# Expert feed-forward of a 7x7 attention layer: the waits of the scatter-add and the place of the output bias

**Profiler page.** One profiled execution on the slowest core, in us unless ns is written; L12 is line 12 of the kernel. 1 busy time (PEld: TensorE's weight loads), 2 busy tenths in 40 slices (PEclk: granted clock), 3 DMA queues, 4 the chain that ended last, 5 costly groups with the idle time before them and its releaser, 6 DMA issues. The chain is left out here.

```text
span 2334.3 us, 61845 instructions
## 1 busy us (share of the span) xinstructions
PE 1912.6 (82%) x14136; PEld 1757.4 (75%) x14137; DVE 1618.5 (69%) x5371; ACT 1197.5 (51%) x3854; POOL 1145.8 (49%) x1459
## 2 busy tenths in 40 slices
PE   2878999989998998998998738888887877788875
PEld 2878888888888888898888736766666666676664
DVE  2567988888899889888999665555555555555553
ACT  1445666566666666665666444444444444444442
POOL 0335666565665656665656434444344434444433
PEclk8788999999999999999999669999999999999998
DMA  2786666666666666677666243333333333333332
GB/s 82 134 139 120 132 131 128 123 126 126 128 132 134 127 124 134 128 127 128 128 133 133 77 158 57 59 59 59 60 58 58 60 58 58 60 58 59 59 61 40
DMA packets 220469, 230.90 MB, mean 99 GB/s; under 512 B 23704, under 2 KB 210265, under 8 KB 220016
## 3 DMA queue, kind: packets, MB, share of 16 engines
q1 hardware_dynamic: 180288, 176.22, 37.5%
q0 software_dynamic: 40128, 54.06, 15.1%
HBM read 148.69 MB, written 82.75 MB: 99 GB/s over the span
## 5 line engine op out<-in xcount | busy, mean ns | idle before, releaser
L1305 POOL DMA_INDIRECT out<-f_y,f_id x204 | 322.5, 1581 | 563.6 <-DMA out<-f_y,f_id 507.7
L625 PE MATMUL ps_o<-pT,v_win 100*128 100x64 f32 x3136 | 419.7, 282 | 35.0 <-DMA v_win<-v_pad 32.4
L625 PEld LDWEIGHTS ps_o<-pT,v_win 100*128 100x128 f32 x3136 | 400.0, 202 | 54.4 <-issue 32.3
L1231 POOL TENSOR_TENSOR s_sb<-s_sb,rs 128x300 f32<-128x300 f32 x336 | 195.4, 582 | 474.9 <-DVE rs L1002 472.6
L1161 ACT ACTIVATE s_sb<-s_sb,mx 128x100 f32<-128x100 f32 x784 | 289.2, 370 | 116.9 <-DVE mx L992 112.6
L982 DVE SCALAR_TENSOR_TENSOR s_sb<-ps_s,mask_sb 64x200 f32<-64x200 f32 (+1 forms) x672 | 267.7, 398 | 64.7 <-PE ps_s L597 51.3
L597 PE MATMUL ps_s<-k_pad,q_bd 128*128 (+1 forms) x1568 | 277.0, 305 | 0.6 <-DVE s_sb L982 0.6
L1191 ACT CAST f_hh<-pf_t 128x512 fp32r<-128x512 f32 x204 | 119.5, 586 | 278.8 <-PE pf_t L739 278.8
L1270 POOL DMA_INDIRECT slots<-xn,pos x224 | 222.3, 993 | 65.9 <-issue 58.6
L764 PE MATMUL pf_y<-w_hi,f_hh 128*128 x816 | 248.7, 305 | 0.2 <-issue 0.2
L750 PE MATMUL pf_x<-id_sb,f_x 128*128 128x128 f32 x408 | 88.4, 299 | 189.7 <-DMA f_x<-slots 189.6
(11 more groups left out here) (141 smaller groups left out, 5237.0 us busy)
## 6 DMA issues: line engine op xcount, KB each, us to landing
v_win<-v_pad SPq DMA_DIRECT2D x560, 140.0 KB
f_x<-slots SPq DMA_DIRECT2D x204, 136.0 KB, 2.1
x_in<-in_x SPq DMA_DIRECT2D x56, 224.0 KB, 13.2
v_pad<-v_sb SPq DMA_DIRECT2D x224, 56.0 KB
x_res<-in_x SPq DMA_DIRECT2D x56, 224.0 KB, 10.4
out<-x_sb SPq DMA_DIRECT2D x56, 224.0 KB, 10.3
w_first<-in_W SPq DMA_DIRECT2D x8, 512.0 KB, 11.2
w_next<-in_W SPq DMA_DIRECT2D x8, 512.0 KB, 5.6
```

Of the source, the lines that this page charges most:

```text
L625: mm = pe.matmul(dst, v_win[0:KK, b.parity, 2 * (U0[kb // G] + u) + t, P * g:P * g + P], pT[0:KK, kb % 2, u, HG * QQ * t:HG * QQ * (t + 1) ...
L1231: pool.tensor_tensor(s_sb[:, kb, 0:n, :], s_sb[:, kb, 0:n, :], rs[:, kb, 0:n].unsqueeze(2).broadcast_to([P, n, KK]), ALU.mult).then_inc(pr ...
L1305: pool.indirect_dma_start(out, bass.IndirectOffsetOnAxis(ap=f_id[:, b.slot(4), :], axis=0), f_y[:, b.slot(4), :], None, compute_op=ALU.add ...
```

**Old kernel.**

| | before |
|---|---|
| median of 3 runs | 2329.29 us (2323.87 to 2335.61) |
| span of the profiled execution | 2334.3 us |
| TensorE matmul busy | 1912.6 us, 82% |
| TensorE weight load busy | 1757.4 us, 75% |
| VectorE busy | 1618.5 us, 69% |
| ScalarE busy | 1197.5 us, 51% |
| GpSimd busy | 1145.8 us, 49% |
| chain that ended last: transfer `out<-f_y,f_id` | 33% of the span |
| first slices of the expert stage | from about 1376 us |

**Reference program.**

```python
x = x + neighbourhood_attention(ln_c(x), ...)       # 4 x 56 x 56 x 256, window 7 x 7, 8 heads
t = x.reshape(12544, 256)
# _L0_ffn_ref(ln_t(t), ...)
logits = xf @ gate_w + gate_b                        # 8 experts
probs = softmax(logits)
top2_vals, top2_idx = top_k(probs, 2)
cw = zeros((N, 8)).at[arange(N)[:, None], top2_idx].add(top2_vals)
for w1, bb1, w2, bb2, we in experts:                 # 256 -> 512 -> 256
    h = gelu(xf @ w1 + bb1)
    y = h @ w2 + bb2
    acc = acc + we[:, None] * y
t = t + acc
```

**Patch.** The output bias is added by VectorE out of PSUM, and ScalarE scales the sum afterwards; the copy of the bias row is gone. The copy of the gate weight goes from GpSimd to VectorE. The counter of landed scatter-adds becomes two, one for even and one for odd tiles. A tile's scatter-add waits by a constant schedule for the tile two before it, and for the tile just before it by a count that a third row of the table holds: that count includes the tile before only where the tile is the first of its expert or lies behind the last expert.

```diff
+            dve.wait_ge(table_steps, link(dve.tensor_scalar(t_st[:], t_st[:], 0.0, None, ALU.is_equal)))
+            dve.wait_ge(table_steps, link(dve.scalar_tensor_tensor(out=t_st[:], in0=t_ex[:], scalar=float(E), in1=t_st[:],
+                                                           op0=ALU.is_ge, op1=ALU.max)))
+            link(dve.scalar_tensor_tensor(out=table[:, 2, :], in0=t_st[:], scalar=16.0, in1=lnd_sb[:], op0=ALU.mult, op1=ALU.add))
...
 SyncE, before the load of a tile's slots
-                    for count in due(slot_numbers_kept, n.lin(2, -6), sp):
+                    for count in due(slot_weights_kept, n.lin(1, -3), sp):
+                        sp.wait_ge(slot_weights_kept, count)
+                    for count in due(slot_numbers_kept, n.lin(1, -3), sp):
                         sp.wait_ge(slot_numbers_kept, count)
...
 TensorE, before the output of tile b
-                    for count in due(expert_out_weighted, b.lin(1, -1)):
-                        pe.wait_ge(expert_out_weighted, count)
+                    for count in due(expert_out_biased, b.lin(1, -1)):
+                        pe.wait_ge(expert_out_biased, count)
...
 VectorE
-            begin, fetch, expert_of = experts(mybir.EngineType.DVE, 1, 1)
+            begin, fetch, expert_of = experts(mybir.EngineType.DVE, -1, 1)
...
-                    dve.tensor_copy(f_b[:, n.slot(4), :], bias).then_inc(output_biases_kept, 1)
+                    mine = bass.AP(f_x[:].tensor, e + (n.slot(4) * ROW + C), [[4 * ROW, P], [1, 1]])
+                    dve.tensor_copy(f_cw[:, n.slot(4), :], mine).then_inc(slot_weights_kept, 1)
...
-                    dve.scalar_tensor_tensor(out=f_y[:, b.slot(4), :], in0=f_b[:, b.slot(4), :], scalar=f_cw[:, b.slot(4), :],
-                                             in1=f_t[:, b.parity, :], op0=ALU.mult, op1=ALU.add).then_inc(expert_out_biased, 1)
+                    dve.tensor_tensor(f_t[:, b.parity, :], pf_y[b.parity][:], bias, ALU.add).then_inc(expert_out_biased, 1)
...
 ScalarE
-                    act.activation(f_t[:, b.parity, :], pf_y[b.parity][:], ACT.Copy, scale=f_cw[:, b.slot(4), :]).then_inc(expert_out_weighted, 1)
+                    for count in due(expert_out_added[b.parity], b.turn(16, -0)):
+                        act.wait_ge(expert_out_added[b.parity], count)
+                    act.activation(f_y[:, b.slot(4), :], f_t[:, b.parity, :], ACT.Copy, scale=f_cw[:, b.slot(4), :]).then_inc(expert_out_weighted, 1)
...
 GpSimd
-                    pool.tensor_copy(f_cw[:, n.slot(4), :], mine).then_inc(slot_numbers_kept, 1)
                     pool.tensor_copy(f_id[:, n.slot(4), :], f_x[:, n.slot(4), C + E:C + E + 1]).then_inc(slot_numbers_kept, 1)
...
-                    for count in due(expert_out_added, b.lin(16), pool):
-                        pool.wait_ge(expert_out_added, count)
+                    for count in due(expert_out_added[b.parity], b.turn(16, 16), pool):
+                        pool.wait_ge(expert_out_added[b.parity], count)
+                    pool.wait_ge(expert_out_added[(b.c + 1) % 2], pool.lower_val(landed[i.static, i.c]))
+                    pool.wait_ge(zeros_made, 1)
                     pool.indirect_dma_start(out, bass.IndirectOffsetOnAxis(ap=f_id[:, b.slot(4), :], axis=0),
-                                            f_y[:, b.slot(4), :], None, compute_op=ALU.add).then_inc(expert_out_added, 16)
+                                            f_y[:, b.slot(4), :], None, compute_op=ALU.add).then_inc(expert_out_added[b.parity], 16)
```

More of the change, by code:

```diff
@@ L87, in build @@
 def build(nc, x, wqT, wkT, wvT, woT, bq, bk, bv, bo, gate_w, gate_b, mask, own, ident, expert_no, first_slot, dummy, lower,
-          numbers, tile_no, W1, b1, W2, b2, out):
+          numbers, tile_no, landed_before, W1, b1, W2, b2, out):
     NIMG, H, W, C = x.shape
@@ L128, in build @@
         HC = HID // P
-        table = sb("table", [1, 2, NU], mybir.dt.int32)
+        table = sb("table", [1, 3, NU], mybir.dt.int32)
         base_sb = sb("base_sb", [P, 1, E])
@@ L133, in build @@
         tno_sb = sb("tno_sb", [1, NU])
+        lnd_sb = sb("lnd_sb", [1, NU])
         slot_base = sb("slot_base", [P, 2, E])
         id_sb = sb("id_sb", [P, P])
+        clear_sb = sb("clear_sb", [P, C])
         none_sb = sb("none_sb", [1, E])
@@ L240, in build @@
         f_xl = keep_sb("f_xl", [P, 2, G, P], F32R)
-        f_b = keep_sb("f_b", [P, 4, C])
-        with nc.sbuf_tensor("w_next", [P, 2, WE], F32) as w_next:
+        with nc.sbuf_tensor("beside_sums", [P, C, 4], F32), nc.sbuf_tensor("w_next", [P, 2, WE], F32) as w_next:
             pass
@@ L334, in build @@
         slots_loaded = [sem(f"slots_loaded{p}", 16 * NU // 4) for p in range(4)]
-        slot_numbers_kept = sem("slot_numbers_kept", 2 * NU)
+        slot_weights_kept = sem("slot_weights_kept", NU)
+        slot_numbers_kept = sem("slot_numbers_kept", NU)
         slots_turned = sem("slots_turned", NU)
@@ L345, in build @@
         expert_out_made = sem("expert_out_made", NU)
-        output_biases_kept = sem("output_biases_kept", NU)
         expert_out_weighted = sem("expert_out_weighted", NU)
         expert_out_biased = sem("expert_out_biased", NU)
-        expert_out_added = sem("expert_out_added", 16 * NU)
+        expert_out_added = [sem(f"expert_out_added{p}", 16 + 16 * NU // 2) for p in range(2)]
         def due(s, value, alone=None):
@@ L374, in run @@
                 body(Band(0, c, total, unroll))
-        TAB_STEPS = 15
+        TAB_STEPS = 18
         TILES = {"total": NU, "lead": 4, "after": 1, "unroll": 12}
@@ L424, in _ @@
             sp.dma_start(tno_sb[:], bass.AP(tile_no.tensor, 0, [[NU, 1], [1, NU]])).then_inc(weights_loaded, 16)
+            sp.dma_start(lnd_sb[:], bass.AP(landed_before.tensor, 0, [[NU, 1], [1, NU]])).then_inc(weights_loaded, 16)
             sp.dma_start(num_sb[:], numbers).then_inc(weights_loaded, 16)
@@ L459, in body @@
                                      zero_sb[0:PW, :]).then_inc(v_pads_stored, 16)
-                    sp.dma_start(out[NTOK:NTOK + P], zero_sb[:, 0:C]).then_inc(dummy_rows_stored, 16)
                     sp.dma_start(slots[E * NS:E * NS + P], dummy).then_inc(dummy_rows_stored, 16)
@@ L527, in _ @@
                 load_expert(e)
-            sp.wait_ge(dummy_rows_stored, 16 * (2 + E))
+            sp.wait_ge(dummy_rows_stored, 16 * (1 + E))
             sp.wait_ge(table_steps, TAB_STEPS)
@@ L543, in _ @@
             run(sp, ffn, **TILES)
-            sp.wait_ge(expert_out_added, 16 * NU)
+            for p in range(2):
+                sp.wait_ge(expert_out_added[p], totals[id(expert_out_added[p])])
         @block.tensor
         def _(pe):
-            for count in due(weights_loaded, 16 * 19):
+            for count in due(weights_loaded, 16 * 20):
                 pe.wait_ge(weights_loaded, count)
@@ L787, in _ @@
             dve.memset(zero_sb[:], 0.0).then_inc(zeros_made, 1)
+            dve.memset(clear_sb[:], 0.0).then_inc(key_pad_rows_cleared, 1)
             dve.memset(none_sb[:], 0.0).then_inc(key_pad_rows_cleared, 1)
@@ L797, in _ @@
                     dve.memset(bass.AP(kt, at, [[G * KFLAT, P], [1, HALO * PW]]), 0.0).then_inc(key_pad_rows_cleared, 1)
-            for count in due(key_pad_rows_cleared, G * 2 + 4):
+            for count in due(key_pad_rows_cleared, G * 2 + 5):
                 dve.wait_ge(key_pad_rows_cleared, count)
             dve.memset(bass.AP(kt, 0, [[G * KFLAT, P], [KFLAT, G], [PW, KROWS + 1], [1, HALO]]), 0.0).then_inc(buffers_cleared, 1)
-            for count in due(weights_loaded, 16 * 19):
+            for count in due(weights_loaded, 16 * 20):
                 dve.wait_ge(weights_loaded, count)
@@ L1050, in _ @@
             dve.wait_ge(table_steps, TAB_STEPS)
-            begin, fetch, expert_of = experts(mybir.EngineType.DVE, 1, 1)
+            begin, fetch, expert_of = experts(mybir.EngineType.DVE, -1, 1)
             def ffn(i):
                 begin(i)
+                if i.c % 12 != 11:
+                    fetch(i, 2)
                 n = i.at(1)
@@ L1064, in ffn @@
                     dve.tensor_tensor(f_h[:, n.parity, :], pf_h[n.parity][:], bias, ALU.add).then_inc(hidden_biased, 1)
-                    bias = bass.AP(b2_sb[:].tensor, e * C, [[E * C, P], [1, C]])
-                    for count in due(expert_out_biased, n.lin(1, -3), dve):
-                        dve.wait_ge(expert_out_biased, count)
-                    dve.tensor_copy(f_b[:, n.slot(4), :], bias).then_inc(output_biases_kept, 1)
+                    for count in due(slots_loaded[n.slot(4)], n.turn(16, 16, ring=4), dve):
+                        dve.wait_ge(slots_loaded[n.slot(4)], count)
+                    for count in due(expert_out_weighted, n.lin(1, -3), dve):
+                        dve.wait_ge(expert_out_weighted, count)
+                    mine = bass.AP(f_x[:].tensor, e + (n.slot(4) * ROW + C), [[4 * ROW, P], [1, 1]])
```

(54 more changed lines are left out.)

**After the run.** Faster: a run takes 8.2% less time than it did.

| | before | after |
|---|---|---|
| median | 2326.58 us (2318.06 to 2335.61) | 2135.72 us (2122.77 to 2150.62) |
| ratio to before, 95% interval | | 0.9178 (0.913 to 0.9227) |
| span of the profiled execution | 2334.3 us | 2121.0 us |
| TensorE matmul busy | 82% | 88% |
| last step of the attention stage, start | 1340.3 us | 1351.2 us |

The change makes the kernel 191 us faster. The forecast was 130 us and 2199 us, with 2160 us as its low end: right in direction and about what paced the old kernel, too cautious in size.

A forecast was written before the change was run, and what follows sets the result against it. Serial scatter-adds were taken to bound the expert stage, with TensorE next: 159 us gained, less 10 us for borders, 8 us for table loads and 11 us for clock, leaves 130 us; 2329 - 130 is about 2199 us, range 2160 to 2260 us.

The forecast's parts named there:

- the serial scatter-add paced the loads and TensorE: Expert stage: scatter-adds start 4.53 us apart, GpSimd empties loads behind them, and TensorE waits 33.7 of 200 us for slots.
- TensorE would be next: Expert stage: with two scatter-adds overlapping at 2.3 us a tile, TensorE becomes the limit at 3.87 us a tile.
- The way to a slower kernel: Expert stage: overlapping scatter-adds stay at 4.6 us, GpSimd's register wait adds 60 us; about 2390 us, slower's chance 0.03.
- The 0.3 us a tile: GpSimd before each scatter-add, in the slower case: the added register wait costs this much, 60 us in all.
- TensorE's next pace of 3.87 us a tile: Expert stage: 200 us less 33.7 us of waiting, over 43 tiles; 0.78 us saved on each of 204 tiles, 159 us.
- 11 us for a lower clock: Taken off the gain: a busier TensorE is granted less clock, 1 to 2% of the remaining 790 us.
- 10 us for expert borders and unused tiles: Taken off the gain: seven expert borders and the unused tiles at the end stay serial, an estimated 10 us.
- 8 us for the table entries that VectorE loads at each loop edge: Taken off the gain: three table entries loaded by VectorE, perhaps 0.5 us at each of 16 edges.

**Why the prediction was right about the cause and too small in size.**

**The main cause.** The old kernel let a tile's scatter-add start only when the one before had landed: 3.8 us of transfer and 0.75 us until GpSimd started the next, 4.61 us a tile with the loop's edges, 204 times. The change starts it beside the one before. With everything else of the change left in, and only the count in the table set so that every tile waits for its predecessor, the kernel took 2378.3 us, against 2138.5 us for the changed kernel on the same chip: the overlap is worth 240 us. With the overlap alone put into the old kernel it took 2145.5 us, with scatter-adds 3.51 us apart against 3.50 us. So the moved bias and the moved gate-weight copy brought 3 us in the expert stage, and in the whole kernel nothing that stands out of a spread of some 20 us.

**That the serial scatter-add paced the loads and TensorE, and that TensorE would be next: right.** After the change TensorE no longer waits for slots and is busy 199.46 of 200 us. With 8 of the 12 output matmuls of each tile left out the kernel took 2065.5 us, 73 us less, so TensorE was indeed the limit. The way to a slower kernel, that two scatter-adds in flight each land so much later that the pace stays at 4.6 us, didn't occur: the pace fell to 3.50 us. The 0.3 us a tile that it put on the added wait against a register was too much as well: with one scatter-add at a time the stretch from a landing to the next start grew by 0.10 us, from 0.75 to 0.85 us.

**TensorE's next pace of 3.87 us a tile: the step that failed.** It is 3.43 us inside the loop's body, 3.50 us with everything. The forecast put 0.78 us a tile on this step, 4.65 less 3.87, 159 us in all. The runs show 1.18 us, 4.61 less 3.43, 241 us over 204 tiles: 82 us too little. The forecast's way was to take from 200 us of the old expert stage, some 43 tiles, only the 33.7 us in which the matmul side waited for slots, and to leave in the 5.7 us of issue gaps. TensorE's weight loads, which are rows of their own, had waited 43.1 us for the same slots in the same stretch and 6.5 us at issue:

```profile
PEld pf_x L750 <- DMA f_x<-slots: 43.1, 39, 2.5
...
PEld pf_h L727 <- issue: 6.5, 4, 1.7
```

(200 - 43.1 - 6.5) / 43 is 3.50 us, which is within 0.07 us of the pace inside the loop's body. The matmul rows understate the gap: 43 tiles of 3.43 us are 147 us, which leaves 53 us of the 200, and the weight loads' two waits are 49.6 us of it, the matmuls' two only 39.4 us. That this comes from the ends of matmuls, which the profile models, is likely and not shown. The issue gaps at the loop's edge, too, were mostly not TensorE's own, since GpSimd, which paced the loop, had one of its own there, 1.86 us in place of 0.49 us:

```profile
1910.77 1.86 issue
```

After the change TensorE's edge costs 0.4 us. A second look at the old trace would have given the pace without any sum: its first tiles, whose slots had been loaded ahead, ran at TensorE's own pace. VectorE's first addition of each tile in the kernel before:

```profile
1391.59 0.69 DVE L1064 TENSOR_TENSOR f_h<-pf_h,b_sb 128x512 f32<-128x512 f32 x1 [0.51 <-PE pf_h L727]
...
1395.02 0.69 DVE L1064 TENSOR_TENSOR f_h<-pf_h,b_sb 128x512 f32<-128x512 f32 x1 [0.51 <-PE pf_h L727]
...
1398.44 0.69 DVE L1064 TENSOR_TENSOR f_h<-pf_h,b_sb 128x512 f32<-128x512 f32 x1 [0.51 <-PE pf_h L727]
...
1401.87 0.69 DVE L1064 TENSOR_TENSOR f_h<-pf_h,b_sb 128x512 f32<-128x512 f32 x1 [0.51 <-PE pf_h L727]
```

3.43, 3.42 and 3.43 us: the pace of the loop's body after the change.

**11 us for a lower clock: wrong.** The forecast inferred it from the attention stage, where TensorE is busy 91% and the granted clock was 0.97. With TensorE busy 99.7% the clock was 1.00 in both traces of the changed kernel. The Trainium skill, in "TensorE: Matmul & The Clock Gate", section "What's actually happening", says that the default is the throttled state and activity releases it; by that rule a fuller TensorE loses nothing, and the trace agrees. The mean busy share alone doesn't give the clock, though: with the output matmuls left out, TensorE was busy 177 of 200 us at 0.97, and in the old expert stage 160 of 200 us at 1.00.

**10 us for expert borders and unused tiles, 8 us for the table entries that VectorE loads at each loop edge: about right together.** Both sizes were guesses without a row behind them. 203 distances at 3.43 us would be 696 us; 709.6 us were measured, so borders, tail and loop edges cost 13 us. Here is the tail of the changed kernel, where the tiles behind the last expert go one at a time:

```profile
2099.19 1.56 POOL L1319 DMA_INDIRECT out<-f_y,f_id  x1 [3.61 <-ACT f_y L1222]
2103.85 1.57 POOL L1319 DMA_INDIRECT out<-f_y,f_id  x1 [2.90 <-DMA out<-f_y,f_id]
2108.51 1.55 POOL L1319 DMA_INDIRECT out<-f_y,f_id  x1 [3.08 <-DMA out<-f_y,f_id]
2113.05 1.55 POOL L1319 DMA_INDIRECT out<-f_y,f_id  x1 [3.00 <-DMA out<-f_y,f_id]
```

The distances are again 4.5 to 4.7 us. The inner borders cost less: after a long distance of 4.72 us comes a short one of 2.14 us, together two tiles at 3.43 us, since TensorE goes on while one scatter-add is late.

**Not foreseen: some 30 us given back outside the expert stage.** The expert stage is 226 us shorter, the kernel only 191 to 197 us, so 29 to 35 us are lost again. In the traces the attention stage, whose code is unchanged, ended at 1351 and 1363 us with the change and at 1340 and 1333 us without. The old kernel with nothing but a larger table and one unused buffer, which put its later buffers 1632 bytes further on, took 2361.6 us against 2341.4 us, ratio 1.008 (1.0049 to 1.0111), and its scatter-adds kept their pace. The changed kernel has these two additions and one more buffer, so the places of its buffers can account for about 20 us; the rest stays open. Executions of the old kernel differ by as much (2325 to 2353 us), so the share isn't known more closely. The kernel with the whole change and one scatter-add at a time fits: it was 43 us slower than before, about 18 us by its longer way from a landing to the next start and about 19 us by its buffers, with 6 us left over, which is within its spread.

**How the errors add up.** The forecast of 130 us was 96 us short in the expert stage: 82 us by TensorE's pace, 11 us by the clock, 5 us by borders and table loads, less 2 us of rounding. That the kernel's time was missed by only 63 us is luck: the unforeseen loss in the other stage hid a third of it.

**What to carry to other kernels.**

A chain of landings in which each transfer waits for the one before is worth breaking even if only at most two are in flight, where a cheap count can say which neighbours may touch the same rows: 4.61 us a tile became 3.50 us, though the added waits on GpSimd make its serial chain 0.10 us longer. Read the next limit from a stretch of the old trace in which the present one doesn't bind yet, such as the first tiles of a loop whose inputs are prefetched, or from the weight loads' waits, not the matmuls'. And measure an added buffer by itself before reading a difference of 1% in a stage that the change doesn't touch.

**What the runs showed of the hardware.**

- An indirect scatter-add of 128 rows of 1 KB keeps GpSimd 1.57 us and lands 3.8 us after its start; with two in flight on one queue they started 3.12 and 3.73 us apart in turn in steady state, 3.43 us in the mean, paced by TensorE, with single distances down to 1.93 us. The Trainium skill, in "Perfetto Trace Analysis", section "DMA Instruction — SWDGE (GPSIMD)", says that the instruction's interval ends with the descriptors, not with the data; the 1.57 and 3.8 us agree.
- The counters: the Trainium skill, in "DMA: Bandwidth & Descriptors", section "Why a DMA increments its semaphore by 16 and not by 1", asks for one semaphore per transfer in flight, because a later transfer's early completions can fill the count of an earlier one. The change has two for two in flight; no run here tried one.
- On GpSimd's serial chain a wait against a value in a register took 0.02 us, as one against a constant did; one more wait behind it, whose count was long full, made the stretch from a landing to the next start 0.85 us in place of 0.75 us.
- Buffers 1632 bytes further on, with the same instructions, made the old kernel about 20 us longer in the median, most of it in the attention stage of 1.3 ms. In one trace of each, 41.5 us apart in that stage, the waits for transfers grew (18.7 to 34.2 us and 22.6 to 33.4 us) and the granted clock fell from 0.96 to 0.94; why is open.
